# Source tiles and edge-free batches taken in turn in the third and fourth layer of a two-block graph network

## The diff under test

The function that builds a part of the list takes a further argument: how many sources stand ahead of each batch. In the third layer they are 10, 3, 3, 2 and 2, so no source is left over. In the fourth they are 6, 5 and 5, and four sources follow the last of the three batches. No tile, product or edge step is added or left out, and the windows of the edge steps stay where they are.

```diff
-    def part(name, layer, n, sources):
+    def part(name, layer, n, sources, before=()):
         begin[name] = len(seq)
-        done = 0
+        sources = list(sources)
+        for k in range(n):
+            for pos in sources[:before[k] if before else 0]:
+                put(layer, pos)
+            sources = sources[before[k] if before else 0:]
+            put_batch()
         for pos in sources:
             put(layer, pos)
-        while done < n:
-            put_batch()
-            done += 1
...
-    part("3", 3, batches[0], range(PURE, FREE))
+    part("3", 3, batches[0], range(PURE, FREE), (10, 3, 3, 2, 2))
...
-    part("4", 4, batches[1], range(PURE, FREE))
+    part("4", 4, batches[1], range(PURE, FREE), (6, 5, 5))
```

## The program it belongs to

```python
h = relu(layernorm(x))
x = x + GAT2(relu(GAT1(h)))     # two attention layers: softmax over a node's edges and its self-loop
h = relu(layernorm(x))
x = x + GCN2(relu(GCN1(h)))     # two plain layers: sum over edges, scaled by the nodes' degrees
# x: 10000 x 768 float32; every layer is h @ W (768 x 768) and then a sum over 2500 edges
```

## Where the time went without the edit

| what | value |
|---|---|
| median of 3 runs | 2132.59 us (2122.58 to 2132.97) |
| time of the profiled execution | 2125.84 us |
| its span | 2124.1 us |
| PE busy | 2078.3 us (98%) |
| DVE busy | 1416.2 us (67%) |
| ACT, POOL busy | 921.3 and 913.4 us (43% each) |
| HBM traffic | 195 GB/s over the span |

### Its profile

How to read it: one execution, slowest core, us unless ns; L and a number is a source line. 1 busy time by engine, 2 the same in 40 slices (tenths; PEclk the granted TensorE clock), 3 DMA queues, 4 the chain that set the end, 5 groups by cost and what they waited for, 6 DMA issues and landing times.

```text
span 2124.1 us, 34652 instructions
## 1 busy us (share of the span) xinstructions
PE 2078.3 (98%) x12749; PEld 1292.0 (61%) x12749; DVE 1416.2 (67%) x3210; ACT 921.3 (43%) x1289; POOL 913.4 (43%) x1106
## 2 busy tenths in 40 slices
PE   7999999999999999999999999999999999999997
PEld 4666666656666666666566666666666556656664
DVE  8989754344777788777877676565566647865552
ACT  4444454443545554443445554333344433334331
POOL 3222158724333321265544555443346622437662
PEclk9999999999999999999999999999999999999999
DMA  5998999995999989998787766566789837766552
GB/s 184 234 223 199 220 211 175 170 191 165 224 227 228 244 228 228 224 228 205 261 304 246 216 192 188 181 245 220 268 322 328 245 104 232 233 224 216 194 194 102
DMA packets 342287, 463.14 MB, mean 218 GB/s; under 512 B 238067, under 2 KB 238265, under 8 KB 341990
## 3 DMA queue, kind: packets, MB, share of 16 engines
q1 hardware_dynamic: 301750, 288.23, 53.2%
q0 software_dynamic: 40368, 172.69, 26.8%
HBM read 235.03 MB, written 179.98 MB: 195 GB/s over the span
## 4 chain that ended last, share of the span: by engine, by line
PE 88%; DVE 5%; DMA 3%; issue 2%; POOL 1%; ACT 1%; SPq 0%; POOLq 0%; DVEq 0%; ACTq 0%
PE ps_h L1168 68%; PE ps_h L1192 11%; PE ps_z L1128 4%; PE ps_e L1271 1%; PE ps_e L1272 1%; PE ps_e L1261 1%; PE ps_e L1262 1%; DMA row_in_wide<-rows,pos_agg 1%; DVE bn L1358 1%; DMA row_x<-in_x,perm_x 1%; DMA res<-x_rows 0%; DVE z_lo L1424 0%; DMA edge_mem<-rows,sorted_dst_i 0%; DVE pre L1380 0%; DVE pre L1384 0%
## 5 line engine op out<-in xcount | busy, mean ns | idle before, releaser
L1168 PE MATMUL ps_h<-w_hi,x_keep 128*128 128x384 f16 x2808 | 582.0, 326 | 2.2 <-issue 2.2
L1168 PEld LDWEIGHTS ps_h<-w_hi,x_keep 128*128 128x128 f16 x2808 | 273.5, 98 | 178.3 <-issue 3.4
L1168 PE MATMUL ps_h<-w_hi,z_hi 128*128 128x384 f16 x1452 | 356.0, 327 | 0.4 <-DVE w_lo L1348 0.4
L1168 PE MATMUL ps_h<-w_lo,z_hi 128*128 128x384 f16 x1452 | 355.8, 327 | 0.0
L1168 PE MATMUL ps_h<-w_hi,z_lo 128*128 128x384 f16 x1452 | 355.4, 327 | 0.0
L1168 PE MATMUL ps_h<-w_lo,x_keep 128*128 128x384 f16 x1404 | 342.9, 326 | 0.0
L984 ACT ACTIVATE row_wide<-ps_h,grow 128x768 f32<-128x768 f32 x159 | 142.9, 899 | 363.3 <-PE ps_h L1168 361.9
L1424 DVE TENSOR_TENSOR z_lo<-ps_z,z_hi 128x768 f16<-128x768 f32 x121 | 115.4, 953 | 200.5 <-ACT z_hi L997 199.9
L799 POOL TENSOR_SCALAR veps<-mv 128x1 f32<-128x1 f32 x158 | 48.0, 304 | 449.0 <-DVE mv L1361 446.2
L1168 PEld LDWEIGHTS ps_h<-w_lo,z_hi 128*128 128x128 f16 x1452 | 142.5, 98 | 94.8 <-issue 1.4
L1168 PEld LDWEIGHTS ps_h<-w_hi,z_lo 128*128 128x128 f16 x1452 | 142.4, 98 | 94.6 <-issue 1.0
(11 more groups left out here) (268 smaller groups left out, 3638.6 us busy)
## 6 DMA issues: line engine op xcount, KB each, us to landing
rows<-row_wide SPq DMA_DIRECT2D x159, 384.0 KB
rows<-row_wide SPq DMA_DIRECT2D x40, 385.5 KB
row_in_wide<-in_x SPq DMA_DIRECT2D x40, 384.0 KB, 4.2
row_in_wide<-rows SPq DMA_DIRECT2D x40, 384.0 KB, 4.9
x_rows<-pre SPq DMA_DIRECT2D x40, 384.0 KB, 4.5
res<-x_rows SPq DMA_DIRECT2D x40, 384.0 KB, 4.8
pure_rows<-row_wide SPq DMA_DIRECT2D x39, 384.0 KB
row_in_wide<-pure_rows SPq DMA_DIRECT2D x39, 384.0 KB, 5.2
```

Of the source, the lines that this page charges most:

```text
L1168: last = nc.tensor.matmul(ps_h[s][:, a, 0:HALF], zp[:, c, :], wp[:, c, a * HALF:(a + 1) * HALF], start=(c == 0 and zp is zh and wp is hi), ...
```

## Timing with the edit

Slower: a run takes 0.73% more time than it did.

| what | before | after |
|---|---|---|
| median | 2132.59 us (5 runs, 2122.58 to 2134.66) | 2146.35 us (5 runs, 2138.60 to 2149.82) |
| ratio to before | 1 | 1.0073, 95% interval 1.0053 to 1.0093 |
| time of the profiled execution | 2125.84 us | 2148.76 us |
| its span | 2124.1 us | 2147.0 us |
| PE busy | 2078.3 us (98%) | 2083.7 us (97%) |

The account below looks back on a forecast made before the run. PE was taken to bound the kernel, leaving only its idle time to win: 5 us saved less 2 us for a new wait gives 3 us, so 2132.6 - 3 = 2129.6 us; predicted 2129 us, between 2116 and 2144 us.

Parts of the forecast that it names:

- no change beyond half a per cent: Whole kernel: time stays within 0.5% (10.7 us) of before; chance 0.74.
- The ground: Whole kernel: PE bounds it, its work is unchanged, and an order can win only PE's idle time.
- The idle time: PE idle in the third layer's source stretch and two fourth-layer stretches: 9.4 us together, 0.4%; about half expected to go.
- The fourth layer: Fourth layer: 2.0 us idle in each of two stretches; spreading the load likewise saves 3 us.
- The 2 us that were to be saved in the third layer: Third layer, after the first ten sources: sources in short groups with lighter windows between save 2 us.
- The new wait: Third layer, batches behind two sources: SP stands still, next source's load starts a window late, mostly hidden; 1 us each.
- The way to the slower side: Standstill not hidden: 20 us added less 5 saved, about 2148 us; slower by over 0.5% had chance 0.18.
- Its terms for the third layer's crossed batches: Within the slower case: two tight batches lose 5.85 us each, the four other crossed ones 2 us each.

## Looking back

### Why the prediction was wrong

The prediction was 2129 us, between 2116 and 2144 us, with no change beyond half a per cent as the likeliest; the kernel took 2146.35 us. The main cause is that sources set between the third layer's batches made their preparation late: with the change made in the third layer alone the kernel was 0.99% slower (2150.09 us), and from its first product to the first stripe of batch 4 that layer took 331.7 us in place of 314.6 us. (A source is a tile that edges may read; a batch is three third-layer tiles, its stripes, and their three fourth-layer tiles.) About 11 of these 17.1 us stand in the two stretches where only two sources part two batches, and there SP, the queue that issues the transfers, stood still for up to 18.1 us.

- The ground, that PE bounds the kernel and an order can only move PE's idle time, was right: the work is unchanged (the same instructions, DVE busy for 1414.6 us against 1416.2 us). The idle time was undercounted. The third layer's sources start at 1013.5 us and not at about 1033, so the 2.9 us of idle time from 1020 to 1040 us belonged to them too.
- The fourth layer was right in direction and undersized: 3 us were foreseen, and with the change made there alone the kernel was 0.31%, 6.6 us, faster. Its sources, too, start earlier than the rows were read for, at 1494.5 us and not at about 1520. In the traces the time from that layer's first product to its mixed tiles fell from 269.7 to 264.3 us.
- The 2 us that were to be saved in the third layer because sources come in short groups with lighter windows between did not come. The average load of a stretch was taken for the load of a window. Batch 0's preparation moved among the first ten sources, and these alone lost some 9.9 us, where all twenty had lost 8.5 us. Batches 1 and 2 cost some 2 us each. A batch's rows were prepared one to a window when batches followed each other; three windows apart, the last of the three falls into a source's own window, and DVE has two preparations of 3.2 us there beside an edge step. What such a pair costs is not shown. With the rows moved to windows of their own and the standstill left, the kernel went from 1.0073 to 1.0053 of the time before, but the intervals of the two overlap, and the third layer of that run's trace took 337.5 us, more than with the change.
- The new wait, priced at 1 us for each of the two batches behind two sources because loads have two windows of lead, was mis-sized, and this is the step on which the range hung. The two batches began 60.0 and 60.6 us after the batches ahead of them, where a batch and two sources take about 40.0 + 2 x 7.3 = 54.6 us unhindered: 5.4 and 6.0 us. The queue was taken to stand for one window of 5.85 us. It stood for 18.1 us ahead of each of the two, from the first stripe of the batch before to the third: a batch's tiles have no row stores that would hold it back, and it runs ahead to the blocked transfer. A stand of 12.4 us ahead of a batch behind three sources cost little (that stretch lost 2.0 us). A wait of 6.3 us was there before the change too, and the batches around it still followed each other at 40.0 us. With the blocked transfer sent two windows later, the two stretches took 7.4 us less together; with the rows moved to windows where the buffer is free, 7.6 us less. (The load of 5.2 us that the prediction priced is that of edge-free rows; a source's load, at 4.9 us, changes little.)
- With the rows of the four batches in windows of their own and no standstill the kernel took 2132.02 us, 1.0021. That both together are worth 0.52%, about 11 us, is shown. In the traces they are 8.6 us of the third layer, of which some 7 us are the standstill's.
- Another 0.52% against the kernel with the change in the fourth layer alone stayed, 8.3 us of the third layer in the traces (323.1 us against 314.8 us). It is mostly DVE: with one addition of each preparation cut to a column, these two lists were 4.8 us apart in the median and 2.9 us in the third layer. In the dense stretches DVE is busy for 19.0 to 19.2 of 20 us. Putting the five batches in a row after ten sources and the other ten behind them cost 0.15%, which is within the intervals, and 2.7 us in the trace. Whether that is what stays with the lighter DVE was not tried.
- The way to the slower side that the prediction named, at about 2148 us, came within 2 us of the measured time. Its terms for the third layer's crossed batches were near: 5.85 us for each of the two tight ones (5.4 and 6.0 measured), 2 us for each of the other two (2.2 and 2.0). That the total fits as well is partly luck: the crossed batches of the fourth layer lost nothing, that layer gave 6.6 us back, and the 2 us to be saved in the third layer did not come.

The Trainium skill's page "PSUM — Partial Sum Buffer" says, under "Engine vs sequencer instructions", that the queues of ScalarE, VectorE and GpSimdE are strictly first in, first out. The trace agrees: behind batch 1, a source's statistics were done on DVE at 1207.7 us, and POOL came to its first step on them at 1211.2 us, after three other transfers that stood ahead in its program. What a window holds on one engine is therefore a sum, and here its last item came 3.5 us late.

### What to carry to other kernels

Judge a new order by what each engine has to do in each step of it, not by the mean load of the stretches that are mixed: DVE's mean load was 67% before and 66% after, and yet an addition of 0.96 us less in each preparation took 5.4 us off the 8.3 us that were left. Before a transfer with a wait is put ahead of loads on one queue, find when that queue reaches it, not when the step is due: here a queue that nothing paced stood for 18.1 us where 5.85 us had been counted. Where a list has two parts, time each alone; here one part gave 0.3% and the other took 1%. Where an experiment brings a delay of its own, compare stretch by stretch: sending one blocked transfer later won 7.4 us in one place, and another stretch of that run was 6.9 us longer.

### What the hardware showed beside

A wait of PE can cost more than its length. After one of 4.12 us at the start of the third layer, pairs of matmuls of the same size took 0.85 us, and 0.49 us further on:

```profile
1048.38 1.51 PE L1130 MATMUL ps_z<-ident,z 128*128 128x128 f32 x6 [4.12 <-DVE z_lo L1426]
1049.68 0.85 PE L1170 MATMUL ps_h<-w_hi,z_hi 128*128 128x384 f16 x2
1050.32 0.85 PE L1170 MATMUL ps_h<-w_lo,z_hi 128*128 128x384 f16 x2
...
1054.40 0.49 PE L1170 MATMUL ps_h<-w_hi,z_lo 128*128 128x384 f16 x2
1054.72 0.49 PE L1170 MATMUL ps_h<-w_hi,z_hi 128*128 128x384 f16 x2
```

The mean granted clock from 1040 to 1060 us is 0.83, and the slower matmuls start twice as far apart (0.64 us a pair against 0.32 us). The Trainium skill's page "TensorE: Matmul & The Clock Gate", under "What's actually happening", has the array's clock at half rate, 1.2 GHz, when it has been idle. The trace agrees here, but not each wait is followed by it: after one of 3.46 us that ends at 1905.8 us, the granted clock from 1900 to 1920 us is 1.00. The mean over the whole span fell from 0.997 to 0.991.
